# Second image's output summed in PSUM by products with the identity and a diagonal

## The diff under test

The first image keeps its path, with the parts of its last stage in a new order. For the second image the output of 128 tokens (4 image rows, one "tile") is a slice of PSUM with tokens on partitions and channels along the columns. A product of blank data opens each bank; then the following are accumulated: `own` of the tile with the identity, each image row's column-scan states (96x32) with `c_diag` = diag(Cv), and each image row's row-scan states, read with a stride, with `c_diag`. The diagonals' terms are added into `own` by GpSimd, the last two chunks' by VectorE. Some of these products stand between the scan's pieces. VectorE copies the first bank and ScalarE the second, and each token (384 bytes) is stored on its own; before, a partition's four neighbouring tokens (1,536 bytes) were one run. Declarations of semaphores and some removed functions are left out here.

```diff
+    y_t = out.rearrange("b (t r) w c -> b (r w) t c", r=P // W)
...
-        OUT_BANKS = [[job_ps, pt_ps], [qt_ps, op_ps]]
+        OUT_BANKS = [[job_ps, pt_ps], [op_ps, scan_ps]]
...
-        POOL_CHUNKS = [[(0, 4), (4, 8)], [(0, 2), (2, 4), (4, 6)]]
-        DVE_CHUNKS = (6, 8)
-        POOL_ROWS = H // 2
-
-        ALONG_CHUNKS = [[(0, 4), (4, 8)], [(0, 2), (2, 4), (4, 6), (6, 7), (7, 8)]]
+        DOWN_CHUNKS = [(0, 4), (4, 8)]
+        LINE_CHUNKS = [(0, 3), (3, 6), (6, 8)]
+        TILES = N_TOK // P
+
+        OWN_AT = {15: (0, 1), 17: (1, 2), 19: (2, 3)}
+        COLUMNS_AT = {13: (0, 2), 15: (2, 3), 17: (3, 4), 19: (4, 5)}
...
+        def line_part(k, c0, c1):
+            first, step = LINES[k].start, LINES[k].step
+            return slice(first + step * CHUNK * c0, first + step * (CHUNK * c1 - 1) + 1, step)
...
-            for i in range(2):
-                for u in range(2):
-                    sp.wait_ge(out_copied[i], u + 1)
-                    half = slice(NJ // 2 * C * u, NJ // 2 * C * (u + 1))
-                    sp.dma_start(y_v[i][:, half], by_token[:, i, half]).then_inc(stored, 16)
+            for u in range(2):
+                sp.wait_ge(out_copied, u + 1)
+                half = slice(NJ // 2 * C * u, NJ // 2 * C * (u + 1))
+                sp.dma_start(y_v[0][:, half], by_token[:, 0, half]).then_inc(stored, 16)
+            for u in range(2):
+                sp.wait_ge(tiles_copied[u], 1)
+                n = TILES // 2
+                sp.dma_start(y_t[1][:, n * u:n * u + n, :], by_token[:, 1, n * C * u:n * C * (u + 1)].rearrange("p (t c) -> p t c", c=C)).then_inc(stored, 16)
...
-            def out_transposes(i, u):
-                pe.wait_ge(y_ready[i], u + 1)
-                after(pe, y_pool, i * u)
+            def out_transposes(u):
+                pe.wait_ge(y_ready, u + 1)
                 for j in range(NJ // 2):
-                    done = nc.tensor.transpose(OUT_BANKS[i][u][:, C * j:C * j + C], y_cm[:, i, u * (NJ // 2) + j, :], ident[0:C, 0:C])
-                done.then_inc(out_done[i], 1)
+                    done = nc.tensor.transpose(OUT_BANKS[0][u][:, C * j:C * j + C], y_cm[:, u * (NJ // 2) + j, :], ident[0:C, 0:C])
+                done.then_inc(out_done, 1)
+
+            def tile(t):
+
+                return OUT_BANKS[1][2 * t // TILES][:, C * (t % (TILES // 2)):C * (t % (TILES // 2) + 1)]
+
+            def open_tiles(u):
+                nc.tensor.matmul(tile(TILES // 2 * u), blank[:, :], blank[:, 0:C], start=True, stop=False)
+
+            def out_own(t0, t1):
+
+                group = next(n for n, (c0, c1) in enumerate(LINE_CHUNKS) if t1 <= c1)
+                pe.wait_ge(lines_added[1], 2 + 2 * min(group + 1, len(LINE_CHUNKS) - 1))
+                if t1 == TILES:
+                    pe.wait_ge(last_lines, 2)
+                for t in range(t0, t1):
+                    nc.tensor.matmul(tile(t), own[:, 1, P * t:P * t + P], ident[0:C, 0:C], start=False, stop=False)
+
+            def out_columns(c0, c1):
+
+                pe.wait_ge(scan_add[1], pieces_through(PIECES[1], c1 - 1))
+                for h in range(CHUNK * c0, CHUNK * c1):
+                    part = slice(W * (h % CHUNK), W * (h % CHUNK) + W)
+                    nc.tensor.matmul(tile(h // CHUNK)[part], state[:, 1, h // CHUNK, h % CHUNK, 0:W], c_diag[:, :], start=False, stop=False)
+
+            def out_rows(u):
+
+                pe.wait_ge(scan_add[1], len(PIECES[1]))
+                for h in range(H // 2 * u, H // 2 * (u + 1)):
+                    part = slice(W * (h % CHUNK), W * (h % CHUNK) + W)
+                    done = nc.tensor.matmul(tile(h // CHUNK)[part], rows(1, 0, W)[:, :, h], c_diag[:, :], start=False, stop=(h >= H // 2 * (u + 1) - CHUNK))
+                done.then_inc(tiles_done, 1)
...
-            keep_busy(3, job_ps)
+            pe.wait_ge(averaged2, 1)
+            open_tiles(0)
+            keep_busy(2, job_ps)
+            pe.wait_ge(dr_made, 1)
             for p in range(len(PIECES[1])):
                 scan_product(1, p)
+                if p == 4:
+                    pe.wait_ge(scan_add[0], len(PIECES[0]))
+                    open_tiles(1)
+                if p in COLUMNS_AT:
+                    out_columns(*COLUMNS_AT[p])
+                if p in OWN_AT:
+                    out_own(*OWN_AT[p])
             for u in range(2):
-                out_transposes(0, u)
-            keep_busy(12, scan_ps)
-            for u in range(2):
-                out_transposes(1, u)
+                out_transposes(u)
+            out_columns(5, 6)
+            out_own(LINE_CHUNKS[1][0], LINE_CHUNKS[1][1])
+            out_rows(0)
+            out_columns(6, TILES)
+            out_own(LINE_CHUNKS[2][0], TILES)
+            out_rows(1)
...
+            weigh_down(*DOWN_CHUNKS[0])
+            weigh_along(*DOWN_CHUNKS[0])
             for c0, c1 in SCAN_GROUPS:
                 scan_inputs(1, CHUNK * c0, CHUNK * c1)
-            act.wait_ge(scan_add[0], len(PIECES[0]))
-            nc.scalar.activation(weighed_lines[:, :, :], diagonals(0), ACT.Copy, scale=cvec).then_inc(line_terms[0], 1)
-            for chunks in POOL_CHUNKS[0][1:]:
-                weigh_down(0, *chunks)
+            weigh_down(*DOWN_CHUNKS[1])
+            weigh_lines(0, 0, CHUNKS)
             own_part(1)
-            for chunks in ALONG_CHUNKS[0]:
-                weigh_along(0, *chunks)
-            for n, chunks in enumerate(POOL_CHUNKS[1]):
-                weigh_down(1, *chunks)
-                if n:
-                    weigh_along(1, *ALONG_CHUNKS[1][n - 1])
-            for chunks in ALONG_CHUNKS[1][len(POOL_CHUNKS[1]) - 1:]:
-                weigh_along(1, *chunks)
-            for i in range(2):
-                for u in range(2):
-                    out_copy(i, u)
+            weigh_along(*DOWN_CHUNKS[1])
+            for chunks in LINE_CHUNKS[:-1]:
+                weigh_lines(1, *chunks)
+            for u in range(2):
+                out_copy(u)
+            tiles_copy()
...
-            def weigh_lines():
+            def add_lines(c0, c1):
 
                 dve.wait_ge(scan_add[1], len(PIECES[1]))
-                dve.wait_ge(line_terms[1], 2)
-                nc.vector.scalar_tensor_tensor(direct[:, 1], diagonals(1), cvec, direct[:, 1], ALU.mult, ALU.add).then_inc(line_terms[1], 1)
-
-            def add_lines():
-                dve.wait_ge(line_terms[1], 3)
-                dve.wait_ge(down_pool[1], len(POOL_CHUNKS[1]))
-                dve.wait_ge(down_dve, 1)
-                for k, line in enumerate(LINES):
-                    nc.vector.tensor_tensor(own[:, 1, line], own[:, 1, line], direct[:, 1, k, :], ALU.add).then_inc(lines_added[1], 1)
-
-            def add_down(i, c0, c1):
-
-                dve.wait_ge(scan_add[i], pieces_through(PIECES[i], c1 - 1))
-                dve.wait_ge(own_ready[i], 1)
-                part = own[:, i, chunk_rows(c0, c1)].rearrange("c (h w) -> c h w", w=W)
-                nc.vector.scalar_tensor_tensor(part, down(i, c0, c1), cvec, part, ALU.mult, ALU.add).then_inc(down_dve, 1)
-
-            def finish(u):
-
                 dve.wait_ge(lines_added[1], 2)
-                dve.wait_ge(along_weighed[1], len(ALONG_CHUNKS[1]) - 1 + u)
-                part = slice(0, H if u == 0 else POOL_ROWS)
-                nc.vector.tensor_tensor(y_half(1, u)[:, part], half_of(weighed[:, 1, :], u)[:, part], half_of(own[:, 1, :], u)[:, part], ALU.add)\
-                    .then_inc(y_ready[1], 1)
+                for k in range(2):
+                    part = own[:, 1, line_part(k, c0, c1)]
+                    nc.vector.scalar_tensor_tensor(part, diagonal(1, k)[:, CHUNK * c0:CHUNK * c1], cvec, part, ALU.mult, ALU.add).then_inc(last_lines, 1)
+
+            def tiles_copy():
+                dve.wait_ge(tiles_done, 1)
+                n = TILES // 2 * C
+                nc.vector.tensor_copy(by_token[:, 1, 0:n], OUT_BANKS[1][0][:, 0:n]).then_inc(tiles_copied[0], 1)
...
+                    nc.vector.tensor_scalar(c_diag[:, :], ident[0:C, 0:C], cvec, None, ALU.mult)
...
+                    scan_sum(0, next(rest))
             for p in range(len(PIECES[1])):
                 scan_sum(1, p)
-                if p == 1:
-                    scan_sum(0, next(rest))
                 if p == 2:
                     gains(1)
-            add_down(1, *DVE_CHUNKS)
-            weigh_lines()
-            add_lines()
-            for u in range(2):
-                finish(u)
+            add_lines(*LINE_CHUNKS[-1])
+            tiles_copy()
...
+            def add_lines(i, source, c0, c1):
+
+                for k in range(2):
+                    part = own[:, i, line_part(k, c0, c1)]
+                    nc.gpsimd.tensor_tensor(part, part, source[:, k, CHUNK * c0:CHUNK * c1], ALU.add).then_inc(lines_added[i], 1)
...
+            pool.wait_ge(lines_added[0], 2)
+            add_down(0)
             pool.wait_ge(guarded2, 2)
             inverse_root(gn2[:, 1, :], rstd2)
```

(138 more changed lines are left out.)

## The program it belongs to

```python
def s6_scan(x, A, Bv, Cv, Dv, res_scale):
    h0 = jnp.zeros((N, C), dtype=x.dtype)
    dr = Dv + res_scale
    def step(h, xt):
        h = jnp.matmul(h, A) + Bv * xt
        y = Cv * h + dr * xt
        return (h, y)
...
    return y_h + y_v + diag_map + anti_map      # along rows, along columns, two diagonals
...
x = x + _L1_conv_ref(_gn(x), A, Bv, Cv, Dv, res_scale)
```

## Where the time went without the edit

| what | value |
|---|---|
| time, median of 3 runs | 113.61 us (113.56 to 114.14) |
| the profiled execution, its own time | 113.71 us |
| its span on the slowest core | 112.2 us (cores: 111.4 to 112.2) |
| TensorE matmul busy | 103.1 us, 92% |
| VectorE busy | 71.9 us, 64% |
| ScalarE busy | 64.8 us, 58% |
| GpSimd busy | 44.6 us, 40% |
| granted TensorE clock, mean of a core | 0.993 to 1.000 |

### Its profile

The page is one execution under the profiler, slowest core; times in us unless marked ns, Lnnn a source line. Parts: engine busy times, 40 slices in busy tenths (PEclk is TensorE's granted clock), DMA queues, the critical chain, the costliest instruction groups (busy, mean ns, idle before and its releaser), DMA issues.

```text
span 112.2 us, 3985 instructions; the slowest of 8 cores (111.4 to 112.2 us)
## 1 busy us (share of the span) xinstructions
PE 103.1 (92%) x1613; PEld 84.0 (75%) x1613; DVE 71.9 (64%) x181; ACT 64.8 (58%) x133; POOL 44.6 (40%) x53
## 2 busy tenths in 40 slices
PE   6989999699999979999989999899988999899970
PEld 6978667488788867868967888576966888679960
DVE  0345562456679678666664858887656878966860
ACT  0072978549745636778467668737454326693951
POOL 7008689702030547320312157230323007568840
PEclk9999999999999999999999999999999999999998
DMA  2754000531530025000530044230300000000033
GB/s 70 179 102 132 0 6 2 141 101 44 147 89 10 3 75 138 4 6 0 132 94 21 21 107 121 63 75 21 90 6 0 9 3 0 0 0 9 0 140 140
DMA packets 10164, 6.45 MB, mean 58 GB/s; under 512 B 1337, under 2 KB 9913, under 8 KB 10146
## 3 DMA queue, kind: packets, MB, share of 16 engines
q1 hardware_dynamic: 10002, 6.00, 20.1%
q10 hardware_dynamic: 144, 0.20, 0.6%
HBM read 1.36 MB, written 0.79 MB: 19 GB/s over the span
## 4 chain that ended last, share of the span: by engine, by line
PE 65%; ACT 8%; DVE 6%; DMA 6%; SPq 5%; issue 5%; DVEq 2%; POOL 1%; ACTq 0%
PE v_ps L478 7%; PE op_ps L502 7%; PE qt_ps L467 6%; DMA v_sb<-v_tok 6%; SPq L426 5%; PE score_ps L457 5%; PE pt_ps L615 5%; PE job_ps L547 5%; PE scan_ps L601 4%; PE pt_ps L489 4%; PE score_ps L601 4%; PE op_ps L526 4%; ACT state L792 3%; PE qt_ps L601 2%; PE scan_ps L547 2%
## 5 line engine op out<-in xcount | busy, mean ns | idle before, releaser
L1139 POOL TENSOR_TENSOR probs<-probs,mx 128x480 f32<-128x480 f32 (+1 forms) x17 | 16.0, 943 | 45.1 <-DVE mx L906 45.0
L900 DVE TENSOR_TENSOR probs<-score_ps,fixed_in 128x480 f32<-128x480 f32 (+1 forms) x17 | 10.6, 624 | 9.4 <-PE score_ps L457 9.4
L748 ACT ACTIVATE v_tok<-v_ps 120x512 f32<-120x512 f32 (+1 forms) x12 | 7.2, 599 | 9.7 <-PE v_ps L478 7.1
L478 PE MATMUL v_ps<-weights,xw 99*120 99x256 f32 (+1 forms) x48 | 12.5, 384 | 0.1
L739 ACT ACTIVATE q_sb<-qt_ps 128x256 f32<-128x256 f32 x16 | 6.2, 386 | 10.4 <-PE qt_ps L467 10.3
L502 PE MATMUL op_ps<-v_sb,pt_sb 128*32 128x66 f32 x480 | 10.1, 223 | 1.6 <-issue 1.0
L502 PEld LDWEIGHTS op_ps<-v_sb,pt_sb 128*32 128x32 f32 x480 | 7.7, 108 | 4.9 <-issue 4.2
L467 PE MATMUL qt_ps<-xp,weights 99*128 99x128 f32 x64 | 11.0, 294 | 0.0
L906 DVE TENSOR_REDUCE mx<-probs 128x8 f32<-128x480 f32 (+1 forms) x17 | 10.6, 622 | 0.5
L734 ACT ACTIVATE probs<-probs 128x480 f32<-128x480 f32 (+1 forms) x17 | 9.8, 577 | 1.8 <-POOL probs L1139 1.8
L457 PE MATMUL score_ps<-k_bd,q_sb 64*32 64x120 f32 x512 | 10.6, 270 | 0.1
(11 more groups left out here) (138 smaller groups left out, 211.6 us busy)
## 6 DMA issues: line engine op xcount, KB each, us to landing
v_sb<-v_tok SPq DMA_DIRECT2D x24, 123.8 KB, 2.6
out<-by_token SPq DMA_DIRECT2D x4, 192.0 KB, 1.9
v_sb<-v_tok SPq DMA_DIRECT2D x8, 82.5 KB
by_token<-in_x SPq DMA_DIRECT2D x1, 384.0 KB, 4.5
v_sb<-v_tok SPq DMA_DIRECT2D x8, 41.2 KB
weights<-in_weights SPq DMA_DIRECT2D x1, 297.0 KB
by_token<-in_x ACTq DMA_DIRECT2D x1, 192.0 KB, 3.0
by_token<-in_x SPq DMA_DIRECT2D x1, 192.0 KB, 3.6
```

The costliest lines, as they stand in the source:

```text
L478: done = nc.tensor.matmul(dst, xw[:, g % 2, 2 * pair + t, 0:KC * (r1 - r0)], wv.rearrange("c (j e d) -> c e j d", e=2, d=depth), start=Tru ...
L900: nc.vector.tensor_tensor(by_bank(probs[:, s % 2, heads_of(g), 0:NK], g), scores_of(g), by_bank(mask[:, heads_of(g)], g), ALU.add)\
L1139: nc.gpsimd.tensor_tensor(scores, scores, mx[:, s % 2, heads_of(g)].unsqueeze(2).broadcast_to(list(scores.shape)), ALU.subtract)\
```

## Expected

One chain, the second image's scan with TensorE nearly full, then VectorE's tail, was taken as the bound. 3.8 us removed against 5.0 us added, 0.4 us perhaps hidden, left 0.1 us; the store's 0.5 us made 114.0 us, range 112.7 to 115.1.

## Timing with the edit

The kernel now needs 10.1% more time.

| | before | after |
|---|---|---|
| time, median | 113.87 us (4 runs, 113.56 to 114.14) | 125.38 us (4 runs, 125.22 to 125.55) |
| ratio | | 1.1012, 95% interval 1.097 to 1.1054 |
| span of the slowest core, profiled | 112.2 us | 123.7 us |
| TensorE, VectorE, ScalarE, GpSimd busy | 103.1, 71.9, 64.8, 44.6 us | 114.5, 69.7, 61.9, 42.3 us |

A forecast was written before the change was run, and what follows sets the result against it.

The forecast's parts named there:

- Waits there may hide 0.4 us: Between the second image's scan products on TensorE: of 1.4 us of added small products, waits may hide 0.4 us.
- 21 ns for a pass of 32 output partitions: TensorE's 64 added products onto 32 partitions: 128 passes at 21 ns each, 2.7 us.
- 0.09 us for an identity pass: TensorE's eight added identity products: 16 passes of 96 columns at about 0.09 us each, 1.5 us.
- Of the 3.8 us removed behind the scan, 0.1 us is left at the copy's end: Tail after the last sum: VectorE's 3.8 us go, TensorE's added work comes; the copy ends at 109.55 us.
- the 0.8 us that was said: The first image's transposes, hidden until now behind the weighing, add 0.8 us on TensorE.
- The store, 0.5 us more for runs of 384 bytes: Last store: 384-byte runs, one a token, in place of 1,536-byte runs add 0.5 us.

## Looking back

### Why the prediction was wrong

The main cause of the measured outcome is that one TensorE of the eight, another one in each run, runs the last 22 us at half clock. Its span is 123.7 us where the other cores end at 115.0 to 115.7 us, about 8 of the 11.5 us. Behind it is one idle stretch of TensorE, 0.55 us at 98 us, that the new order of ScalarE's and GpSimd's work makes on every core. Three products of zeros put into that stretch brought the time from 125.38 to 117.59 us. Moving VectorE's gain operation ahead of GpSimd's add, so that the stretch did not arise, brought it to 116.72 us. And a stall of 0.88 us put into the kernel before brought that from 113.92 to 119.28 us. Why it is one core of eight, and another each time, stays open. The forecast had no term for the clock, which was 0.993 to 1.000 on all cores of the kernel before; it looked at where TensorE works and never at where the reordered side engines would let it idle. That it leaned to slower is no merit: 8 of the 11.5 us came by a way that it did not have.

- *The order of work ahead of the scan.* The prediction had no term for it. ScalarE's second weighing moved up by 1.2 us, so GpSimd's add of 96x512 now runs under VectorE's 96x1 gain operation, which then takes 1.01 us instead of 0.15 us and holds up the scan's next sum. With the gains made two sums earlier the operation took 0.14 us, the scan was 0.78 us shorter, no core fell, and the time was 116.72 us. The Trainium skill, GPSIMD Engine Reference, section 1 (Specifications), says that GpSimd shares its SBUF interfaces with VectorE, with contention for VectorE instructions in a two-port mode or with two SBUF inputs. The trace agrees on the second: the gain operation has two such inputs, and it ends with the add (98.27 and 98.26 us); the scan's sums, with one input from PSUM, keep their 0.29 and 0.36 us under GpSimd's adds.
- *"Waits there may hide 0.4 us" of the products between the scan's pieces.* This step failed. The products inside the scan were put at 1.4 us, 1.0 us of it showing. They cost 2.38 us (both with the gains made early, the scan took 14.60 us with them and 12.22 us with all of them behind it), while behind the scan the same products cost 1.50 us, near the 1.4 us of the sum. TensorE was as full as the prediction said. The rows of the four visits come to 2.6 us: 1.4 us for the 40 passes, 0.6 us for the six identity passes, and 0.6 us because after each scan product the small loads start some 0.15 us late. So waits hid some 0.2 us of it, and the net was 1.0 us more than the sum's 1.4 us, not 0.4 us less.
- *21 ns for a pass of 32 output partitions.* Right in a long group: 20 ns with 32 passes in a row, strided reads included. In short groups it was too low: eight passes took 0.31 us, 39 ns each, so that the 40 inside the scan took 1.4 us and not 0.84 us.
- *0.09 us for an identity pass.* Too low: it was read from transposes, which the profile counts as one instruction. The passes of 96x128 weights took 0.11 us in groups of two and 0.16 us in groups of four, so the eight products took 2.1 us and not 1.5 us, 1.45 us of it behind the scan.
- *Of the 3.8 us removed behind the scan, 0.1 us is left at the copy's end.* With 1.0 us more in the scan, the prediction's own terms put the last sum's end at 105.8 us and the copy's at 109.55 us, a tail of 3.8 us. It took 4.57 us, only 0.3 us less than the 4.86 us of before, mostly by the dearer identity passes; the first image's transposes took the 0.8 us that was said. And the scan ended 3.4 us later, so the copy ended 3.1 us later on an undisturbed core. VectorE's adds did leave the path; what took their place costs as much.
- *The store, 0.5 us more for runs of 384 bytes.* Close: from the copy's end to the end of the span it is 2.98 against 2.54 us, 0.44 us. With the gains made early it was 2.94 us. This was read from the traces alone; no kernel changed the store by itself.

Without the clock's fall and the stall the change was still a loss, and still above the range: 116.72 us with both gone, 2.5% over the kernel before. That is 2.34 us in the scan and 0.4 us in the store less 0.3 us in the tail, plus 0.46 us that are in the trace ahead of the second image's scan, before 93.00 us, whose cause stays open.

### What to carry to other kernels

When work moves between engines, list which operations of VectorE and GpSimd will now overlap, and look for one with two SBUF inputs just ahead of something on the path; here one of one column took 1.01 us instead of 0.15 us beside an add. Count a new idle stretch of TensorE, even one of half a microsecond, as a risk to everything behind it: here one of 0.55 us cost 7.8 us, as on eight cores the slowest sets the time, and three products of zeros in it took that back. And put new small products where the array would idle, not between the pieces of a recurrence that already fills it; where they stand together in long groups they are also cheaper (20 against 39 ns a pass).

### What the runs showed of the hardware

- TensorE's clock fell from 2.4 to 1.2 GHz at about 101.3 us on core 6, after an idle stretch of only 0.54 us that ended at 98.42 us, at a point where it was busy all the time again. The Trainium skill, TensorE: Matmul & The Clock Gate, Part 1, tells of two such levels, with half rate for an idle array and activity releasing it; the traces agree on the two levels, but core 6 stayed at the lower one through 18 us of work. In the runs compared, no core of eight fell where that stretch did not arise or was filled, one in each of four runs fell with 0.55 us, and four to eight with 0.74 us.
- The clock need not come back under work: on core 6 after the change it stayed at 0.50 from 102 us to the end, with TensorE busy 3.00 of 3.00 and 4.00 of 4.00 us in the windows up to 118 us, while the kernel before with the stall got it back at about 111.3 us on core 1.
- The kernel before had a collision of its own, which the change took away. Two operations of VectorE (96x384, one SBUF tensor input) took 1.75 us in the first row under GpSimd's add (core 3 before), and 0.91 us in the second, after the change, beside operations of GpSimd with one input (96x32):

```profile
94.22 1.75 DVE L979 TENSOR_SCALAR state<-x,gn,s_bv 96x384 f32<-96x384 f32 x2
94.34 1.48 POOL L1151 TENSOR_TENSOR own<-own,weighed 96x512 f32<-96x512 f32 x1
```

```profile
94.79 0.91 DVE L1031 TENSOR_SCALAR state<-x,gn,s_bv 96x384 f32<-96x384 f32 x2
```
